# A feed-forward and state-space block on one core: a static row of 320 expert slots, with the down projection in three fp32r passes

## The chip, the core and the metric

One NeuronCore of one Trainium2 chip runs the whole program. The metric is device time in microseconds (us), lower is better, the median of several executions. TensorE, VectorE, ScalarE, GpSimd and SyncE are written PE, DVE, ACT, POOL and SP, as in the rows of the profile.

## What is computed

Eight sequences of 512 tokens with 128 features, all in float32, go through a mixture of experts, a state-space layer (the mixer) and the same mixture of experts again:

```python
x = L0_attn_u
x = x + 0.5 * _L0_ffn_ref(_layernorm(x), router_w, router_b, w1, b1, w2, b2, sw1, sb1, sw2, sb2)
x = x + _L0_attn_ref(_layernorm(x), W_in, conv_w, conv_b, dt_bias, A_log, D_param, norm_w, W_out)
x = x + 0.5 * _L0_ffn_ref(_layernorm(x), router_w, ...)

# _L0_ffn_ref
probs = softmax(xf @ router_w + router_b); tw, ti = top_k(probs, 8); tw = tw / sum(tw)
for e in range(64):                       # every expert on every token
    h = silu(xf @ w1[e] + b1[e]) @ w2[e] + b2[e]          # 128 -> 32 -> 128
    acc += (weight of e for the token, 0 if not among its 8) * h
shared = sum over 2 of silu(xf @ sw1 + sb1) @ sw2 + sb2   # 128 -> 256 -> 128

# _L0_attn_ref
z, xBC, dt = split(u @ W_in.T); xBC = silu(causal depthwise conv of 4 taps)
state = state * exp(dt * A) + dt * x * B;  y = state * C + D * x      # 4 heads of 64, state of 128
out = rmsnorm(y * silu(z)) * norm_w @ W_out.T
```

## The kernel before, in words

**Blocks and slots.** Four experts of 32 hidden columns make one routed block of 128, so 64 experts are 16 routed blocks; the two shared experts are 4 more. One feed-forward of one sequence is a run of 20 blocks (`BLOCKS`), shared ones first, and 8 sequences times 2 feed-forwards are 16 runs, 320 blocks. The time axis of the code is the slot: in a slot each engine issues one block's work and whatever the tables assign to that slot.

**One block** goes through the engines like this. PE computes `up` (L582 to L584): three fp32r matmuls of 128 by 128 weights on 512 columns, for the hi and lo parts of the weights `w1` and of the normed input `xn`, into one of three PSUM banks `up_ps`. ACT applies Silu with the bias (L854). For a routed block DVE multiplies the bank by the tile `gates` into `hidden` (L1084); for a shared block ACT writes `hidden` itself. PE then computes `down` (L596), one float32 matmul of W2's block on `hidden`, which shows as two MATMUL records, and adds it up in the bank `acc_ps`; it is issued `LAG` = 3 slots after the block's `up`. `hidden` is a ring of `RING` = 5. The matmul of the biases b2 (L593) opens each run's sum.

**Gates.** A run's 512 by 64 expert weights are transposed on PE (`cwT`), copied by ACT to `weights`, written to device memory by 4 DMAs of SP (L540, `gate_rows`), and read back for each routed block by 4 DMAs (L553) that spread each expert's row over 32 partitions of `gates`, a ring of `GATE_RING` = 4: SP waits until the block four before has been gated, and issues the next four.

**Router.** Ahead of a run its input is normed (DVE statistics, POOL's power for the root), transposed (`r_xnT`, L605), multiplied by the router weights (L627, four float32 matmuls of 64 columns, eight records), and goes through softmax, top 8 (DVE, POOL) and `cwq` (POOL, L1138). ACT makes `xn_hi` (L792) and POOL `xn_lo` = `r_xT` - `xn_hi` (L1144), the operands of `up`. The block `ffn_y` (ACT L845, PE L605, DVE L1095) closes a run and adds it to `x`.

**Mixer.** One sequence's state-space layer is spread over some 40 slots: transposes, six fills of three fp32r passes each, the convolution taps on DVE (L1034), `dt` with its exponentials (`exps`, ACT), four seg matmuls (L681) with four Exp on ACT (`decays`, L770 to L780), and from slot 20 on four tiles, one every four slots, each with `tok` (L690, L827), `dx_after`, `dx`, `skip` on POOL (L1167 to L1172), `cb_mask` and `mix` on DVE (L997, L1000), `main` (L716 to L726), `y` (DVE), `yT` and `out` (L707). Around each group of exponentials ACT loads a table for Exp and one for Silu.

**Order.** `iterations` walks i from -2 to 8. An iteration has 2 * `BLOCKS` = 40 slots: the first feed-forward of sequence i + 1 (slots 0 to 19), the second one of sequence i - 1 (slots 20 to 39), the mixer of sequence i, and the routers of sequences i + 2 and i - 1 with one shared softmax. The tables `AT` and `AT_END` give each step its slot. Iterations 2 to 5 are a hardware loop (`Fori`), the others are written out. Where a feed-forward is missing (its sequence does not exist), its 20 slots hold no block: this is so in iterations 0 and 7, each of which has one run and one mixer, and in -1 and 8. Iteration -2 holds only the first router.

**Start.** `prepare_phase` issues 23 DMAs (the whole input x as one DMA, L114), transposes the mixer's weights on PE, and ends with a barrier at which SP waits for x (L137). Then ACT and DVE split W1 in one piece each (L840, L1076).

## Time and profile before

| what | value |
|---|---|
| device time, median of 3 runs | 818.11 us (816.52 to 819.85) |
| profiled execution, device time | 815.43 us |
| its span, first to last instruction | 813.7 us |
| mean granted clock of PE | 0.982 of full speed |
| busy: PE, DVE, ACT, POOL | 749.5, 454.3, 419.1, 216.8 us |
| DMA | 77.16 MB, 95 GB/s mean |

Busy times are sums over the whole span; a matmul's record is longer than its share of the array, since the next one starts inside it, so the step of PE is read from the starts of successive rows. Idle time of an engine is put down to what ended it. The profiled execution is 1.7 us longer than its span and 2.7 us under the median of the three runs.

### The profile page before, as it was taken

The numbers are of one execution on the slowest core, as the hardware profiler recorded it, in microseconds if no ns is written. First come the engines' busy times: TensorE is split into PE (matmuls) and PEld (weight loads), VectorE is DVE, ScalarE is ACT, GpSimd is POOL, SyncE is SP. The second block draws the span as 40 slices with busy tenths as digits, with TensorE's granted clock in tenths as the row PEclk, the third lists the DMA queues.
The fourth block names the chain that finished last, engine by engine and source line by source line (L and its number), as shares of the span: only waits on it lengthen the run. The fifth ranks groups of instructions, "written<-read, shape, count | busy, mean of one in ns | idle before, by whom it ended". The sixth has DMA issues, their size and how long they took to land.

```text
span 813.7 us, 11865 instructions
## 1 busy us (share of the span) xinstructions
PE 749.5 (92%) x3102; PEld 494.6 (61%) x3102; DVE 454.3 (56%) x1221; ACT 419.1 (52%) x712; POOL 216.8 (27%) x368
## 2 busy tenths in 40 slices
PE   1397997899999999999999999999999999799796
PEld 1363665666767666666767666666766666567452
DVE  0434556675666556574656656574646557737323
ACT  1453583476444844476444844476445843654432
POOL 1302026214420352114320352024310432432200
PEclk9999999999999999999999999999999999799799
DMA  8143430332433234332434244332434242024043
GB/s 217 52 126 82 115 99 8 91 94 70 123 103 104 66 110 124 92 100 68 124 96 109 59 121 122 85 100 69 122 89 122 54 126 83 13 68 135 25 124 103
DMA packets 61695, 77.16 MB, mean 95 GB/s; under 512 B 18424, under 2 KB 26328, under 8 KB 61656
## 3 DMA queue, kind: packets, MB, share of 16 engines
q1 hardware_dynamic: 60660, 76.49, 34.4%
q8 instruction: 16, 0.26, 0.1%
q10 hardware_dynamic: 868, 0.19, 0.1%
q14 instruction: 23, 0.19, 0.1%
q0 software_dynamic: 128, 0.03, 0.0%
HBM read 72.44 MB, written 4.19 MB: 94 GB/s over the span
## 4 chain that ended last, share of the span: by engine, by line
PE 78%; SPq 6%; DVE 4%; ACT 3%; issue 3%; POOL 2%; DMA 2%; DVEq 0%; POOLq 0%; ACTq 0%
PE acc_ps L596 29%; PE up_ps L582 8%; PE up_ps L583 8%; PE up_ps L584 8%; SPq L553 6%; PE d_ps L726 3%; PE c_ps L681 2%; PE c_ps L627 2%; PE acc_ps L593 2%; PE b_ps L605 2%; PE a_ps L707 2%; PE c_ps L605 1%; DMA gates<-gate_rows 1%; PE d_ps L721 1%; PE c_ps L690 1%
## 5 line engine op out<-in xcount | busy, mean ns | idle before, releaser
L596 PE MATMUL acc_ps<-hidden,w 128*128 128x512 f32 x640 | 329.1, 597 | 3.6 <-DVE hidden L1084 3.5
L1084 DVE TENSOR_TENSOR hidden<-up_ps,gates 128x512 f32<-128x512 f32 x256 | 176.2, 690 | 260.5 <-ACT up_ps L854 203.1
L854 ACT ACTIVATE up_ps<-up_ps,cols 128x512 f32<-128x512 f32 x256 | 168.8, 662 | 255.8 <-PE up_ps L584 255.6
L582 PE MATMUL up_ps<-xn_hi,w_hi 128*128 128x512 f32 x320 | 238.7, 746 | 2.1 <-POOL xn_lo L1144 0.8
L596 PEld LDWEIGHTS acc_ps<-hidden,w 128*128 128x128 f32 x640 | 110.4, 190 | 37.0 <-DVE hidden L1084 11.3
L583 PE MATMUL up_ps<-xn_lo,w_hi 128*128 128x512 f32 x320 | 128.5, 401 | 0.0
L584 PE MATMUL up_ps<-xn_hi,w_lo 128*128 128x512 f32 x320 | 128.1, 400 | 0.0
L582 PEld LDWEIGHTS up_ps<-xn_hi,w_hi 128*128 128x128 f32 x320 | 61.8, 193 | 87.0 <-issue 53.2
L583 PEld LDWEIGHTS up_ps<-xn_lo,w_hi 128*128 128x128 f32 x320 | 62.0, 194 | 63.5 <-issue 62.1
L584 PEld LDWEIGHTS up_ps<-xn_hi,w_lo 128*128 128x128 f32 x320 | 61.3, 191 | 14.8
L854 ACT ACTIVATE hidden<-up_ps,cols 128x512 f32<-128x512 f32 x64 | 43.8, 688 | 32.6 <-PE up_ps L584 30.8
L1124 POOL TENSOR_TENSOR logits_sb<-logits_sb,peak 128x256 f32<-128x256 f32 (+1 forms) x11 | 8.9, 810 | 174.1 <-DVE peak L914 174.1
L1153 POOL TENSOR_TENSOR seg_rhs<-dA,upto 128x512 f32<-128x512 f32 x32 | 32.3, 1042 | 59.4 <-DVE dA L964 59.4
L1167 POOL TENSOR_TENSOR dx_after<-tok,dt_after 128x256 f32<-128x256 f32 x24 | 15.1, 627 | 102.8 <-ACT tok L827 102.8
L726 PEld LDWEIGHTS d_ps<-dx,mix 128*128 128x128 f32 x256 | 33.4, 193 | 7.0 <-issue 5.4
L1034 DVE SCALAR_TENSOR_TENSOR gate_chan<-a_ps,conv_w,gate_chan 128x511 f32<-128x511 f32 (+2 forms) x48 | 35.7, 744 | 2.2 <-ACT gate_chan L814 1.6
L726 PE MATMUL d_ps<-dx,mix 128*128 128x64 f32 x256 | 32.9, 272 | 3.5 <-DVE mix L1000 3.2
L1170 POOL TENSOR_TENSOR dx<-tok,dt 128x256 f32<-128x256 f32 x32 | 21.8, 680 | 30.9 <-ACT tok L827 30.9
L1186 POOL TENSOR_SCALAR mean_sq<-sum_sq 128x1 f32<-128x1 f32 x32 | 6.3, 197 | 81.8 <-ACT square L834 81.6
L1000 DVE TENSOR_TENSOR mix<-seg,cb_mask 128x512 f32<-128x512 f32 x32 | 25.7, 804 | 1.1
L1144 POOL TENSOR_TENSOR xn_lo<-r_xT,xn_hi 128x512 fp32r<-128x512 f32 x16 | 20.7, 1292 | 10.5 <-ACT xn_hi L792 10.5
L827 ACT ACTIVATE tok<-c_ps 128x512 f32<-128x512 f32 x32 | 18.9, 591 | 8.6 <-PE c_ps L691 8.6
(183 smaller groups left out, 1077.7 us busy)
## 6 DMA issues: line engine op xcount, KB each, us to landing
gates<-gate_rows SPq DMA_DIRECT2D x1024, 64.0 KB, 2.0
gate_rows<-weights SPq DMA_DIRECT2D x64, 32.0 KB, 1.7
out_x<-x_res SPq DMA_DIRECT2D x8, 256.0 KB, 2.6
prep_win<-in_W_in SPq DMA_DIRECT2D x1, 384.0 KB
hidden<-in_sw SPq DMA_DIRECT2D x1, 256.0 KB, 8.9
w<-in_sw SPq DMA_DIRECT2D x1, 256.0 KB, 6.6
prep_wout_raw<-in_W_out ACTq DMA_DIRECT2D x1, 128.0 KB
b2q<-in_b POOLq DMA_DIRECT2D x4, 8.0 KB, 5.0
```

The costliest lines, as they stand in the source:

```text
L553: sp.dma_start(gates[q * HE:(q + 1) * HE, slot, :], m.gate_rows[side, q, j:j + 1, :].to_broadcast([HE, SEQ])).then_inc(s[f"gate_in{slot}"] ...
L582: nc.tensor.matmul(o, wh, xn_hi[:, side, :], start=True, stop=False)
L583: nc.tensor.matmul(o, wh, xn_lo[:, side, :], start=False, stop=False)
L584: nc.tensor.matmul(o, wl, xn_hi[:, side, :], start=False, stop=True).then_inc(s["up_ready"].sem, 1)
L596: nc.tensor.matmul(acc_ps[:, :], m.w2[:, j * P:(j + 1) * P], hidden[:, n % RING, :], start=False, stop=k == BLOCKS - 1).then_inc(s["down_d ...
L605: last = nc.tensor.transpose(o[:, t * P:(t + 1) * P], tile, m.ident[:, :])
L726: last = nc.tensor.matmul(d_ps[:, h * HD:(h + 1) * HD], mix[:, t % 2, h, :], dx[:, t % 2, h * HD:(h + 1) * HD], start=True, stop=True)
L854: nc.scalar.activation(o if routed(it, n) else hidden[:, n % RING, :], o, ACT.Silu, bias=m.cols[:, j:j + 1]).then_inc(s["silu_done"].sem, 1)
L1000: nc.vector.tensor_tensor(mix[:, t % 2, :, :], seg[:, t, :, :], cb_mask[:, t % 2, :].unsqueeze(1).to_broadcast([P, NH, P]), ALU.mult).then ...
L1034: nc.vector.scalar_tensor_tensor(chan[:, f - 2, back:], ps[:, 0:SEQ - back], m.conv_w[:, f - 2, TAPS - 1 - back:TAPS - back], chan[:, f - ...
L1084: nc.vector.tensor_tensor(hidden[:, n % RING, :], up_ps[k % UP_BANKS][:, :], gates[:, slot, :], ALU.mult).then_inc(s["gated"].sem, 1)
L1153: nc.gpsimd.tensor_tensor(seg_rhs[:, t, :, :], dA[:, t, :].unsqueeze(2).to_broadcast([P, NH, P]), m.upto[:, :].unsqueeze(1).to_broadcast([ ...
```

## The change

The program is written anew around one table. What differs:

- **One row of slots.** `RUNS` lists the 16 runs, first and second feed-forwards mixed, and slot n holds block n % 20 of run n // 20, for 320 slots without a gap, with `LEAD` = 20 slots ahead and `TAIL` = 16 behind. The mixer of sequence b has its slot 0 at 30 + 30 b (`anchor`), so the eight mixers lie between slots 27 and 280. Every engine's program is written out in full, with no hardware loop. Each run has a router of its own (`RT`), with its own softmax: its Exp stands 9 slots ahead of the run, with a table load ahead of it and one behind.
- **Down in three fp32r passes.** ACT copies the finished `hidden` of a block to `h_hi` (fp32r) one slot later; `h_lo` = `hidden` - `h_hi` is made by POOL for routed blocks and by DVE for shared ones. PE's `down` is then w2_hi by h_hi, w2_lo by h_hi, w2_hi by h_lo. W2 is split in five chunks during the first slots. `LAG` is 5 (6 for a run's first block), `RING` (of `h_hi` and `h_lo`) 7, `hidden` a ring of `HIDDEN` = 4, which DVE and ACT may fill only when the `h_lo` of four blocks before is done.
- **Start.** The host packs the inputs into six arrays (x with 512 contiguous floats per partition and sequence), and unpacks the output. SP loads the first sequence, W1 in two pieces, W2, the second sequence, W_in and the rest of x, in this order; there is no transposing of weights, no barrier, and W1 is split in five chunks. `xn_lo` is made right behind the transpose, ahead of `cwq` on POOL. The b2 matmul comes behind a run's fifth block.

The computation is otherwise the same: the same blocks, the same gate DMAs (16 runs of 4 + 64), the same mixer steps at nearly the same slots of their own.

```diff
-RING = 5
-UP_BANKS = 3
-GATE_RING = 4
-LAG = 3
+RING = 7
+UP_BANKS = 3
+GATE_RING = 4
+LAG = 5
+HIDDEN = 4
...
-ORDER = [("shared", ROUTED + e) for e in range(SHARED)] + [("routed", e) for e in range(ROUTED)]
+RUNS = [(0, 0), (0, 1), (0, 2), (0, 3), (0, 4), (1, 0), (1, 1), (0, 5), (1, 2), (0, 6), (0, 7),
+        (1, 3), (1, 4), (1, 5), (1, 6), (1, 7)]
+RUN_OF = {run: r for r, run in enumerate(RUNS)}
+SLOTS = BLOCKS * len(RUNS)
+SSM_FIRST, SSM_EVERY = 30, 30
+LEAD, TAIL = 20, 16
...
+RT = dict(stats=-17, moments=-17, rstd=-16, xn=-15, xnT=-13, logits=-11, peak=-11, shifted=-10, exp=-9,
+          top=-7, rest=-7, top_probs=-6, cwq=-5, cwT=-3, rows_out=0,
+          ffn_y=BLOCKS + LAG, ffn_yT=BLOCKS + LAG + 1, store=BLOCKS + LAG + 5)
...
+WT = dict(hi=[-15, -13, -13, -9, -9], lo=[-14, -12, -12, -8, -8], mixer=9, mixer_lo=10,
+          w2_hi=[-2, 0, 2, 4, 6], w2_lo=[-1, 1, 3, 5, 7])
+LO_ENGINE = ["dve", "dve", "pool", "dve", "pool"]
+W2_LO_ENGINE = ["dve", "pool", "dve", "pool", "dve"]
...
-                def down(it, n):
-                    k, i, side = it.block(n)
-                    j = ORDER[k][1]
-                    if k == 0:
-                        pe.wait_ge(*done(s[f"weights{side}"], it.ffn_batch(side)))
-                        pe.wait_ge(*done(s["ffn_y"], it.run(side) - 1))
-                        nc.tensor.matmul(acc_ps[:, :], m.b2q[:, :], weights[:, side, :],
-                                         start=True, stop=False)
-                    pe.wait_ge(*activated(it, n))
-                    nc.tensor.matmul(acc_ps[:, :], m.w2[:, j * P:(j + 1) * P], hidden[:, n % RING, :],
-                                     start=False, stop=k == BLOCKS - 1).then_inc(s["down_done"].sem, 1)
+    def down(n):
+        r, k = n // BLOCKS, block_of(n)
+        if n < BLOCKS and k % W1_CHUNK == 0:
+            c = k // W1_CHUNK
+            pe.wait_ge(*done(s[f"w2_lo_{W2_LO_ENGINE[c]}"], W2_LO_ENGINE[:c].count(W2_LO_ENGINE[c])))
+        if k == 0:
+            pe.wait_ge(*done(s["ffn_y"], r - 1))
+        pe.wait_ge(*lo_done(s, n))
+        wh, wl = m.w2_hi[:, k * P:(k + 1) * P], m.w2_lo[:, k * P:(k + 1) * P]
+        nc.tensor.matmul(m.acc_ps[:, :], wh, m.h_hi[:, n % RING, :], start=k == 0, stop=False)
+        nc.tensor.matmul(m.acc_ps[:, :], wl, m.h_hi[:, n % RING, :], start=False, stop=False)
+        nc.tensor.matmul(m.acc_ps[:, :], wh, m.h_lo[:, n % RING, :], start=False, stop=k == BLOCKS - 1
+                         ).then_inc(s["down_done"], 1)
+        if k == SHARED:
+            pe.wait_ge(*done(s["weights"], r))
+            nc.tensor.matmul(m.acc_ps[:, :], m.b2q, m.weights[:, r % 2, :], start=False, stop=False)
...
-                        o = up_ps[k % UP_BANKS][:, :]
-                        if not routed(it, n):
-                            act.wait_ge(*done(s["down_done"], i - RING))
-                        act.wait_ge(*done(s["up_ready"], i))
-                        nc.scalar.activation(o if routed(it, n) else hidden[:, n % RING, :], o, ACT.Silu,
-                                             bias=m.cols[:, j:j + 1]).then_inc(s["silu_done"].sem, 1)
+    def block(n):
+        o = m.up_ps[n % UP_BANKS][:, :]
+        if not is_routed(n):
+            act.wait_ge(*lo_done(s, n - HIDDEN))
+        act.wait_ge(*done(s["up_ready"], n))
+        if n == 0:
+            act.wait_ge(s["small_in"], 16)
+        nc.scalar.activation(o if is_routed(n) else m.hidden[:, n % HIDDEN, :], o, ACT.Silu,
+                             bias=m.small[:, C_B1 + block_of(n):C_B1 + block_of(n) + 1]
+                             ).then_inc(s["silu_done"], 1)
...
+    def h_hi(n):
+        act.wait_ge(*done(s["down_done"], n - RING))
+        if is_routed(n):
+            act.wait_ge(*done(s["gated"], nth_routed(n)))
+        else:
+            act.wait_ge(*done(s["silu_done"], n))
+        nc.scalar.activation(m.h_hi[:, n % RING, :], m.hidden[:, n % HIDDEN, :], ACT.Copy).then_inc(s["h_hi"], 1)
...
-                    if routed(it, n):
-                        k, i, _ = it.block(n)
-                        slot, landed = it.gate_slot(n)
-                        dve.wait_ge(*done(s["down_done"], i - RING))
-                        dve.wait_ge(s[f"gate_in{slot}"].sem, landed)
-                        dve.wait_ge(*done(s["silu_done"], i))
-                        nc.vector.tensor_tensor(hidden[:, n % RING, :], up_ps[k % UP_BANKS][:, :],
-                                                gates[:, slot, :], ALU.mult).then_inc(s["gated"].sem, 1)
+    def gated(n):
+        g = nth_routed(n)
+        dve.wait_ge(*lo_done(s, n - HIDDEN))
+        dve.wait_ge(s[f"gate_in{g % GATE_RING}"], (g // GATE_RING + 1) * EPB * 16)
+        dve.wait_ge(*done(s["silu_done"], n))
+        nc.vector.tensor_tensor(m.hidden[:, n % HIDDEN, :], m.up_ps[n % UP_BANKS][:, :],
+                                m.gates[:, g % GATE_RING, :], ALU.mult).then_inc(s["gated"], 1)
...
+    def h_lo(n):
+        dve.wait_ge(*done(s["h_hi"], n))
+        nc.vector.tensor_tensor(m.h_lo[:, n % RING, :], m.hidden[:, n % HIDDEN, :],
+                                m.h_hi[:, n % RING, :].bitcast(F32), ALU.subtract).then_inc(s["h_lo_dve"], 1)
...
+    def h_lo(n):
+        pool.wait_ge(*done(s["h_hi"], n))
+        nc.gpsimd.tensor_tensor(m.h_lo[:, n % RING, :], m.hidden[:, n % HIDDEN, :],
+                                m.h_hi[:, n % RING, :].bitcast(F32), ALU.subtract).then_inc(s["h_lo_pool"], 1)
...
-        with nc.Block() as block:
-            @block.sync
-            def _(sp):
-                sp.dma_start(win[:, :, :], a["W_in"][0:(2 + CB) * P, :].rearrange("(b p) d -> p b d", p=P)
-                             ).then_inc(s["win_in"].sem, 16)
-                sp.dma_start(win_dt[:, :], a["W_in"][(2 + CB) * P:, :]).then_inc(s["win_in"].sem, 16)
-                sp.dma_start(m.x[:, :].rearrange("p (t d) -> p t d", d=D),
-                             a["u"].rearrange("b (t p) d -> p (b t) d", p=P)).then_inc(s["x_in"].sem, 16)
+    sp.dma_start(m.x[:, 0, :], a["x"][:, 0, :]).then_inc(s["x0_in"], 16)
+    sp.dma_start(m.w1_raw[:, 0:SHARED * P], a["w1"][:, 0:SHARED * P]).then_inc(s["w1_shared_in"], 16)
+    sp.dma_start(m.w1_raw[:, SHARED * P:], a["w1"][:, SHARED * P:]).then_inc(s["w1_routed_in"], 16)
+    sp.dma_start(m.w2_raw, a["w2"]).then_inc(s["w2_in"], 16)
+    sp.dma_start(m.x[:, 1, :], a["x"][:, 1, :]).then_inc(s["x1_in"], 16)
+    sp.dma_start(m.win_raw, a["win"]).then_inc(s["win_in"], 16)
+    sp.dma_start(m.x[:, 2:, :], a["x"][:, 2:, :]).then_inc(s["x_in"], 16)
```

**PE, a routed slot without other work (before, then the change).** `up_ps` rows are the up projection, `acc_ps` rows the down projection of the block three slots (now five) back.

```order
L596 MATMUL acc_ps<-hidden,w 128x512
L582 MATMUL up_ps<-xn_hi,w_hi 128x512
L583 MATMUL up_ps<-xn_lo,w_hi 128x512
L584 MATMUL up_ps<-xn_hi,w_lo 128x512
L596 MATMUL acc_ps<-hidden,w 128x512
```

```order
L359 MATMUL up_ps<-xn_hi,w_hi 128x512
L360 MATMUL up_ps<-xn_lo,w_hi 128x512
L361 MATMUL up_ps<-xn_hi,w_lo 128x512
L372 MATMUL acc_ps<-h_hi,w_hi 128x512
L373 MATMUL acc_ps<-h_hi,w_lo 128x512
L374 MATMUL acc_ps<-h_lo,w_hi 128x512
L359 MATMUL up_ps<-xn_hi,w_hi 128x512
```

One float32 matmul, which the trace records as two, has become three fp32r matmuls, with a weight load each; up is as it was.

**POOL, the first two tiles of a mixer (before, then the change).** `tok`, `dt`, `state` are the mixer's, `probs`, `cwq`, `logits` the router's.

```order
L1167 TENSOR_TENSOR dx_after<-tok,dt_after 128x256
L1170 TENSOR_TENSOR dx<-tok,dt 128x256
L1172 TENSOR_TENSOR skip<-tok,rows 128x256
L1132 TENSOR_TENSOR probs<-probs,rest 128x256
L1144 TENSOR_TENSOR xn_lo<-r_xT,xn_hi 128x512
L1167 TENSOR_TENSOR dx_after<-tok,dt_after 128x256
L1170 TENSOR_TENSOR dx<-tok,dt 128x256
L1172 TENSOR_TENSOR skip<-tok,rows 128x256
L1178 TENSOR_TENSOR state_dec<-state,decay 128x256
L1138 TENSOR_TENSOR cwq<-probs,top_inv 128x4x16 x4
L1186 TENSOR_SCALAR mean_sq<-sum_sq 128x1
L1189 TENSOR_TENSOR inv_rms<-mean_sq,minus_half 128x1
```

```order
L979 TENSOR_TENSOR h_lo<-hidden,h_hi 128x512
L956 TENSOR_TENSOR dx_after<-tok,dt_after 128x256
L958 TENSOR_TENSOR dx<-tok,dt 128x256
L960 TENSOR_TENSOR skip<-tok,rows 128x256
L921 TENSOR_TENSOR logits<-logits,peak 128x256
L979 TENSOR_TENSOR h_lo<-hidden,h_hi 128x512 x4
L956 TENSOR_TENSOR dx_after<-tok,dt_after 128x256
L958 TENSOR_TENSOR dx<-tok,dt 128x256
L960 TENSOR_TENSOR skip<-tok,rows 128x256
L926 TENSOR_TENSOR probs<-probs,rest 128x256
L979 TENSOR_TENSOR h_lo<-hidden,h_hi 128x512
L965 TENSOR_TENSOR state_dec<-state,decay 128x256
```

Between the same mixer steps POOL now has a subtraction of 128 by 512 for each routed block, in the order of the slots, and steps of the mixer and the router stand behind it.

**ACT, from a mixer's decays on (the change).** `up_ps`, `hidden` rows are Silu of blocks.

```order
L564 ACT_TABLE_LOAD
L566 ACTIVATE decay<-b_ps 128x48
L571 ACTIVATE seg<-c_ps 128x512
L571 ACTIVATE seg<-d_ps 128x512
L571 ACTIVATE seg<-a_ps 128x512
L571 ACTIVATE seg<-c_ps 128x512
L573 ACT_TABLE_LOAD
L524 ACTIVATE up_ps<-up_ps,small 128x512
L618 ACTIVATE h_hi<-hidden 128x512
L524 ACTIVATE up_ps<-up_ps,small 128x512
L618 ACTIVATE h_hi<-hidden 128x512
L602 ACTIVATE tok<-c_ps 128x512
```

Each slot now has a Silu and, behind it, the copy `h_hi` of the block before; over the program there are 64 table loads where 39 were.

## Rows read from the trace of the kernel before

**Rows 1.** The page: busy time, and what the DMA engines moved in 40 slices

```profile
PE 749.5 (92%) x3102; PEld 494.6 (61%) x3102; DVE 454.3 (56%) x1221; ACT 419.1 (52%) x712; POOL 216.8 (27%) x368
...
GB/s 217 52 126 82 115 99 8 91 94 70 123 103 104 66 110 124 92 100 68 124 96 109 59 121 122 85 100 69 122 89 122 54 126 83 13 68 135 25 124 103
```

**Rows 2.** PE's timeline, a plain slot: start us, us, what

```profile
43.88 1.02 PE L596 MATMUL acc_ps<-hidden,w 128*128 128x512 f32 x2
...
44.97 0.40 PE L583 MATMUL up_ps<-xn_lo,w_hi 128*128 128x512 f32 x1
...
45.44 1.02 PE L596 MATMUL acc_ps<-hidden,w 128*128 128x512 f32 x2
```

**Rows 3.** The chain of work, the same step in two neighbouring iterations: start us, us

```profile
349.91 1.73 PE c_ps L627 x16
...
440.92 1.73 PE c_ps L627 x16
```

**Rows 4.** Busy time per engine over that iteration, granted clock, DMA

```profile
349.91:440.92 91.01, 90.24 (x389) 60.43 (x388) 55.47 (x151) 50.25 (x87) 26.18 (x43) 1.00 0.36 98
```

**Rows 5.** PE's timeline, four transposes of a router and what follows them

```profile
50.10 0.60 PE L605 MATMUL d_ps<-ident,r_xn 128*128 128x128 f32 x4
50.54 1.02 PE L596 MATMUL acc_ps<-hidden,w 128*128 128x512 f32 x2
```

**Rows 6.** SP's queue in the first run: start us, us, gate DMAs

```profile
40.77 31.12 SPq L553 DMA_DIRECT2D gates<-gate_rows  x64
```

**Rows 7.** SP's queue in the last run: start us, us, gate DMAs

```profile
775.25 24.77 SPq L553 DMA_DIRECT2D gates<-gate_rows  x53
```

**Rows 8.** All DMA issues by line: KB each, us to landing

```profile
gates<-gate_rows SPq DMA_DIRECT2D x1024, 64.0 KB, 2.0
```

**Rows 9.** The timeline of the start: first small loads, and the first router

```profile
4.74 0.66 PE L198 MATMUL prep_ps<-ident,prep_win 128*128 128x128 f32 x2 [4.74 <-DMA prep_win_dt<-in_W_in]
...
20.53 0.87 DVE L889 BATCH_NORM_STATS2 r_stats<-x_res 128x6 f32<-128x128 f32 x4 [4.90 <-PEq L108]
...
26.20 0.60 ACT L788 ACTIVATE r_xT<-d_ps 128x512 f32<-128x512 f32 x1 [3.36 <-PE d_ps L605]
...
36.70 0.78 PE L582 MATMUL up_ps<-xn_hi,w_hi 128*128 128x512 f32 x1
```

**Rows 10.** PE's timeline, the last down projection

```profile
807.58 1.13 PE L596 MATMUL acc_ps<-hidden,w 128*128 128x512 f32 x2 [0.76 <-DVE hidden L1084]
```

**Rows 11.** Groups of instructions: count | busy us, mean ns | idle before

```profile
L1144 POOL TENSOR_TENSOR xn_lo<-r_xT,xn_hi 128x512 fp32r<-128x512 f32 x16 | 20.7, 1292 | 10.5 <-ACT xn_hi L792 10.5
...
L820 ACT ACTIVATE gate_chan<-gate_chan 128x512 f32<-128x512 f32 x32 | 20.1, 629 | 3.4 <-DVE gate_chan L1034 3.4
```

**Rows 12.** ACT's timeline, the table load behind a mixer's decays

```profile
191.21 1.28 ACT L780 ACT_TABLE_LOAD   x1
192.51 0.66 ACT L854 ACTIVATE up_ps<-up_ps,cols 128x512 f32<-128x512 f32 x1
193.09 0.59 ACT L796 ACTIVATE weights<-b_ps 128x512 f32<-128x512 f32 x1
```

**Rows 13.** PE's timeline, first matmul of two successive mixer tiles

```profile
393.00 0.49 PE L690 MATMUL c_ps<-ident,gate_chan 128*128 128x128 f32 x3
...
402.64 0.49 PE L690 MATMUL c_ps<-ident,gate_chan 128*128 128x128 f32 x3
```

**Rows 14.** Busy time per engine between those two tiles, granted clock, DMA

```profile
393.00:402.64 9.64, 9.64 (x49) 6.99 (x48) 5.79 (x13) 4.34 (x9) 3.06 (x6) 1.00 0.37 104
```

**Rows 15.** POOL and DVE at one moment, start us, us

```profile
127.06 1.31 POOL L1144 TENSOR_TENSOR xn_lo<-r_xT,xn_hi 128x512 fp32r<-128x512 f32 x1
127.28 1.63 DVE L1000 TENSOR_TENSOR mix<-seg,cb_mask 128x512 f32<-128x512 f32 x1
```

**Rows 16.** Lines 1000 and 1172, all instructions: count, shortest, median, longest ns

```profile
L1000 DVE TENSOR_TENSOR mix<-seg,cb_mask x32: 691/692/1634, 127.3 to 746.0; 128x512 f32<-128x512 f32 x32
L1172 POOL TENSOR_TENSOR skip<-tok,rows x32: 608/615/1058, 125.4 to 743.7; 128x256 f32<-128x256 f32 x32
```

1805 lines of the change are left out of this document (826 added, 979 removed).

## The prediction

> **What bounds the kernel now.** I read the page first, then PE's timeline, then the chain of waits, and last the queues. PE is busy for 92% of the span, ACT and DVE for about half, POOL for 27% [rows 1]. A plain slot lasts 1.56 us from down to down; two fp32r passes take 0.47, one 0.233, so the float32 down is 1.56 - 3 x 0.233 = 0.86 us of PE [rows 2]. The same router step comes back after 91.01 us, once per iteration of 40 slots [rows 3]; PE is busy for 90.24 us of it at full clock, while DVE has 55.47, ACT 50.25 and POOL 26.18 [rows 4]. So in the middle of the program PE alone sets the pace. Of the 91.0 us, 40 x 1.557 = 62.3 is blocks and 28.7 the rest: one mixer and the router work of two runs. A run's router has three groups of four transposes at 0.44 us [rows 5], the logits (twice as many records, 0.83) and a bias matmul of a down's form, 0.86: 3.0 together. A mixer is then 28.7 - 6.0 = 22.7 us of PE.
>
> At the ends PE is not the bound. In the first run SP issues 64 gate DMAs in 31.12 us without a pause, 1.95 us per routed block [rows 6], in the last run 53 in 24.77, 1.87 per block [rows 7], and they land 2.0 us later [rows 8]: where no mixer stretches the slots, SP's queue is slower than PE. The first up projection starts at 36.70 us; its router starts at 20.53, behind the barrier for x, while a small load had landed by 4.74 [rows 9]. The last down starts at 807.58, so 6.1 us of the span of 813.7 follow it [rows 10].
>
> Check: 320 x 1.557 + 8 x 22.7 + 16 x 3.0 + 36.7 = 764.5; the missing 49 us are the stretches with one run in 40 slots, SP's pace, the last router and the tail.
>
> **The change, part by part.**
>
> *Down in three passes.* 3 x 0.233 = 0.70 instead of 0.86 us, so 1.40 per slot. The passes have the shape of those of up, so I take their pace, weight loads included. 320 x 0.158 = 51 us less for PE. Bounds: nothing gained if they cost what the float32 matmul does, 51 at most.
>
> *One row.* Blocks without holes: idle time goes, PE's work doesn't. I sum by stages of slots.
>
> *Start.* The first sequence is one transfer of 256 KB, first in SP's queue; I let it land as the early load did, by 4.7 us. From the statistics to the copy `r_xT` took 5.7 us (20.53 to 26.20) and from there to the first up 10.5 [rows 9], of which one `xn_lo` on POOL, 1.29 us [rows 11], now comes earlier. That alone would give 19.6. But ACT splits W1's second chunk ahead of `r_xT`, and that needs 1.9 MB, 8.6 us at the 217 GB/s of the first slice [rows 1] and a start of 2: about 11 instead of 10.4. With a little more for the chunks on DVE and POOL, **the first up is at 21 us** (19 to 25).
>
> *Slots 0 to 39*, next to no mixer: SP is the bound. `gate_rows` is out and landed 4 us behind the weights, the first gates 4 us later, at 29; fifteen more blocks at 1.95 give 58; 3.6 us for the next `gate_rows` and 31.1 for 16 blocks give 93. PE runs up to three blocks ahead of the gates, so slot 40 starts at about **90 us**, where PE's own work would give 21 + 40 x 1.40 + 9 = 86.
>
> *Slots 40 to 279*, eight mixers in units of 30 slots: 30 x 1.40 + 22.7 + 1.5 x 3.0 = 69.2 us of PE each; 8 x 69.2 less the 3 us of the first mixer that lie earlier: **551 us**. The other engines, per unit:
> - ACT: a Silu's record is 0.66 us but the next starts 0.58 behind it [rows 12]. The window's 50.25 us less 40 Silus is 27.0 for a mixer and two runs [rows 4]. Now 30 Silus, 30 copies from SBUF (0.63 us by record [rows 11], 0.55 by step), 27.0 - 1.4 for half a run, and three more table loads of 1.28 [rows 12]: 63 us. It fits, at 91%.
> - POOL: 24 subtractions, the nearest row being `xn_lo`, the same operation and shapes, 1.29 us [rows 11]: 31. With 26.18 - 2.6 for half a run [rows 4]: 55.
> - SP: 1.5 x 35 = 52. It fits.
>
> *Losses there.* The stretch of tiles is tight. PE had 9.64 us for four slots [rows 13], now 9.64 - 4 x 0.158 = 9.0. POOL had 3.06 there [rows 14]; with 3.2 subtractions (4.1) and about 1.0 of router it has 8.2. And it is not alone: `mix` of DVE, two operands from SBUF, started 0.22 us into an `xn_lo` and took 1.63 us, ending 0.54 behind it, as if it had waited for its end [rows 15], where its median is 0.69; `skip` of POOL takes up to 1.06 instead of 0.61 [rows 16]. DVE's instructions of that kind (`cb_mask`, `mix`, two of `y`, `h_lo` of shared blocks) come to some 2.3 us per four slots, by the 0.69 of a full tile. One after the other that is 10.5 us against 9.0: 1.5 x 4 tiles = 6 us per unit. The 14 other slots have room (some 22 against 33 us), and `h_lo` may be two slots late before `down`, or `gated` four blocks on, waits. So part is absorbed: I take **3 us per unit, 24 in all**, between 0 and 6.4 (51 in all, below). With `h_lo` late, `gated` is late next, and then the bank for up.
>
> The Trainium skill (GPSIMD Engine Reference, "Specifications") says that POOL shares its SBUF interfaces with DVE, with contention from DVE instructions with two SBUF inputs. The trace agrees in the rows just named. Without that rule the loss would be 0, by it up to the 6 us per unit.
>
> *Slots 280 to 319*, no mixer: the first eight at 1.40, twelve at SP's pace, 34, and 33 for the last run, which starts with four shared blocks: **67 us** (PE's own 62).
>
> *Tail*: 6.1, and ahead of it copy 0.6 and subtraction 1.3: **8 us**.
>
> **The sum:** 21 + 69 + 551 + 24 + 67 + 8 = **740 us** of span. The profiled execution was 1.7 us above its span and the median of the runs 2.7 above that: **744 us** as a median, 9% less than 818.1. The parts: 51 from the passes, 16 from the start, some 31 from holes filled, 24 lost again.
>
> **The rivals.**
> - *No loss.* The lags absorb every collision: 716 of span, **720 us**. For it: half of each unit has room. Against: collisions are there already with POOL at 29% of an iteration, and it will be at 80%.
> - *POOL becomes the bound.* Each subtraction waits for a whole `mix`: 1.29 + 0.69 = 1.98 us, 24 x 0.69 = 16.6 more per unit, 55 + 16.6 + 4 for its other steps = 75.6 against 69.2: 8 x 6.4 = 51, **771 us**. For it: both rows of contention. Against: DVE has only some 21 such instructions per unit.
> - *Slower than before.* The same place, heavier: in POOL's queue the mixer's steps stand behind `h_lo`, and `h_lo` behind the mixer's waits for ACT, and each such wait holds `down` and `gated`. The change loses when a unit lasts over 69.2 + (814 - 716) / 8 = 81.5 us, that is when a subtraction costs POOL (81.5 - 24 - 4) / 24 = 2.2 us in place of 1.29, waits included. At 2.3 a unit is 83.2: 8 x 14.0 = 112, **832 us**. For it: nothing in the trace shows POOL at such a load. Against: only 0.45 us was ever added to an operation there.
> - *Table loads cost more than they show.* 64 loads instead of 39. In the trace a load takes 1.28 us and Silu follows 0.02 later [rows 12]. If each cost that much once more, ACT's unit would be 63 + 7 x 1.28 = 72, and the Silu behind a mixer's two loads 2.6 us later: 4 us per unit on top of the forecast, **776 us**. The row speaks against it. The Trainium skill (ScalarE: Activation LUTs, "What ACT_TABLE_LOAD costs") states a drain of about 1.38 us beside the 1.28 for each switch.
> - *The passes don't come cheaper.* fp32r passes behind each other into one bank at 0.29 us: down stays at 0.86, 744 + 51 = **795 us**. Against: up does the same at 0.233.
>
> **How the numbers follow.** Forecast 0.50, no loss 0.12, POOL the bound 0.23, table loads 0.04, passes 0.05, slower 0.06. The range from 719 to 777 takes in all but the last two; of the others some falls out at its ends, since start, gate pace and losses add up to some 10 us either way. A measurement of this kernel can tell 0.5% from no change. Faster by more: 0.93; within: 0.01; slower: 0.06.
>
> **What would show it.** Right: PE's plain slot at 1.40 us, first up at 19 to 25 us, slots of 1.9 us in the first and last two runs with DVE waiting for `gates`, units of 30 slots at 69 to 76 us in which PE waits a few us for `hidden` or `h_lo`, `h_lo` on POOL at 1.3 to 1.5 us and `mix` well over 0.69. Wrong: a granted clock below full in the middle, `h_lo` near 2 us, ACT without a pause in the tiles, or a start bound by loads.

## The result, and the profile after

The change takes 959.4 us (median of 4 runs, 956.95 to 961.34) against 817.3 before (816.27 to 819.85): **1.173 times as long, interval 1.169 to 1.178**. The forecast was 744 us, faster; the measured time lies outside the range and on the other side. The profiled execution spans 959.5 us.

The page of the changed kernel: busy time of each engine, the granted clock of TensorE in 40 slices, and the chain that ended last.

```profile
PE 762.2 (79%) x3408; PEld 591.2 (62%) x3408; DVE 585.2 (61%) x1300; ACT 618.2 (64%) x1069; POOL 557.0 (58%) x638
...
PEclk9899979897989799999897999997979999999898
...
PE 34%; DVE 24%; ACT 16%; POOL 12%; issue 10%; SPq 1%; DMA 1%; DVEq 0%; POOLq 0%; ACTq 0%
```

Before, PE was busy for 92% and nothing else near it [rows 1]. Now nobody is: PE 79%, the others 58 to 64%. The chain is spread over four engines, which is what a pipeline looks like whose engines wait for each other in turn, and in 12 of 40 slices the granted clock is under nine tenths.

The stages, from the first up projections of each run on PE's timeline (us of span):

| stage | predicted | measured |
|---|---|---|
| start to first up | 21 | 20.7 |
| slots 0 to 39 | 69 | 83.3 (20.7 to 104.0) |
| slots 40 to 279 | 575 (8 x 69, and 24 of losses) | 769.9 (104.0 to 873.9) |
| slots 280 to 319 and tail | 75 | 85.6 (873.9 to 959.5) |

The start came out, and so did the plain slot. PE's timeline, start us and us; 403.56 to 404.96 is 1.40 us, as forecast:

```profile
20.69 0.78 PE L359 MATMUL up_ps<-xn_hi,w_hi 128*128 128x512 f32 x1
...
403.56 0.40 PE L359 MATMUL up_ps<-xn_hi,w_hi 128*128 128x512 f32 x1
...
404.96 0.39 PE L359 MATMUL up_ps<-xn_hi,w_hi 128*128 128x512 f32 x1
```

Of the 219 us too many, 195 lie in the eight mixers' stretch. Two of its units (60 slots), with the columns of [rows 4]:

```profile
557.11:751.67 194.56, 155.42 (x712) 121.02 (x710) 124.20 (x273) 124.07 (x218) 112.03 (x132) 0.90 0.25 69
```

A unit lasts 97.3 us instead of 72. PE's work was put at 69.2; it is busy for 77.7, which is the same work at a granted clock of 0.90 in place of 1.00 [rows 4], and idle for 19.6. So 8.5 us per unit are slower matmuls and 19.6 are waits, where the forecast had 3.

The groups of instructions that matter (busy us, mean ns | idle of the engine ahead of them, and what ended it):

```profile
L979 POOL TENSOR_TENSOR h_lo<-hidden,h_hi 128x512 fp32r<-128x512 f32 x256 | 329.6, 1292 | 236.9 <-ACT h_hi L618 235.8
L674 DVE TENSOR_TENSOR hidden<-up_ps,gates 128x512 f32<-128x512 f32 x256 | 174.0, 686 | 259.4 <-ACT up_ps L524 247.7
L618 ACT ACTIVATE h_hi<-hidden 128x512 fp32r<-128x512 f32 x320 | 200.8, 627 | 98.2 <-DVE hidden L674 97.5
...
L359 PE MATMUL up_ps<-xn_hi,w_hi 128*128 128x512 f32 x320 | 145.1, 454 | 33.0 <-DVE hidden L674 32.0
L372 PE MATMUL acc_ps<-h_hi,w_hi 128*128 128x512 f32 x320 | 154.6, 483 | 2.3 <-POOL h_lo L979 2.3
...
L341 PE MATMUL b_ps<-ident,r_xn 128*128 128x128 f32 x64 | 14.8, 374 | 58.7 <-DVEq L728 46.2
```

The subtraction takes 1292 ns and the copy 627, where [rows 11] gave 1292 and 629, and `down` waits 2.3 us in all for `h_lo`. The operations of the split cost what they should and come in time for their own reader. What is late is everything that stands behind them: POOL waits 236 us at the head of its slots for ACT's copy, ACT 98 us for DVE's gating ahead of its copies, and PE waits for bank b, handed over by the add behind a late DVE (L728), for the gated bank of up, and for POOL's `cwq` (us, times, longest; 11.3 us in the first experiment's kernel):

```profile
PE b_ps L341 <- POOL cwq L932: 27.5, 13, 6.3
```

One slot shows how. First up of slot 207 at 641.34 us, of slot 208 at 649.48: 8.14 us. The changed kernel's timeline (rows of the chain of causes alone):

```profile
641.23 1.39 POOL L907 TENSOR_TENSOR r_rstd<-r_var,minus_half 128x4 f32<-128x4 f32 x1
...
642.59 1.26 POOL L979 TENSOR_TENSOR h_lo<-hidden,h_hi 128x512 fp32r<-128x512 f32 x1
642.65 3.32 DVE L698 TENSOR_SCALAR r_xn<-x_res,r_moments,r_rstd 128x128 f32<-128x128 f32 x4 [0.91 <-POOL r_rstd L907]
...
644.38 1.26 POOL L979 TENSOR_TENSOR h_lo<-hidden,h_hi 128x512 fp32r<-128x512 f32 x1
645.90 0.68 DVE L674 TENSOR_TENSOR hidden<-up_ps,gates 128x512 f32<-128x512 f32 x1
646.50 0.68 DVE L726 TENSOR_TENSOR x_res<-b_ps,x_res 128x512 f32<-128x512 f32 x1
...
647.28 1.11 PE L341 MATMUL b_ps<-ident,r_xn 128*128 128x128 f32 x4 [3.38 <-DVEq L728]
...
648.05 0.78 PE L372 MATMUL acc_ps<-h_hi,w_hi 128*128 128x512 f32 x1
```

And the same slot in the kernel of the first experiment below, which has no copy and no subtraction; there it lasts 3.95 us:

```profile
516.10 1.04 POOL L903 TENSOR_TENSOR r_rstd<-r_var,minus_half 128x4 f32<-128x4 f32 x1
...
517.17 1.40 DVE L696 TENSOR_SCALAR r_xn<-x_res,r_moments,r_rstd 128x128 f32<-128x128 f32 x4 [0.18 <-POOL r_rstd L903]
...
518.50 0.68 DVE L672 TENSOR_TENSOR h_hi<-up_ps,gates 128x512 fp32r<-128x512 f32 x1
519.10 0.68 DVE L724 TENSOR_TENSOR x_res<-b_ps,x_res 128x512 f32<-128x512 f32 x1
...
519.89 0.66 PE L341 MATMUL b_ps<-ident,r_xn 128*128 128x128 f32 x4 [0.19 <-DVEq L726]
...
520.30 0.48 PE L372 MATMUL acc_ps<-h_hi,w_hi 128*128 128x512 f32 x1
```

With the split, POOL's power `r_rstd` starts 0.11 us ahead of the slot's first up instead of 1.03 (that up is at 517.13), and takes 1.39 us instead of 1.04. DVE's four `r_xn` wait for it, and take 3.32 us instead of 1.40 while POOL subtracts beside them; gating and the add of ffn_y stand behind them in DVE's queue; the router's transposes wait for the bank that this add releases; PE has nothing to do for 3.38 us instead of 0.19, and after it a matmul record takes 0.78 us instead of 0.48. The granted clock (the column behind POOL's) says why: 1.00 ahead of the gap, and 0.50, the lower of its two levels (1.2 and 2.4 GHz), right behind it.

```profile
641.34:643.00 1.66, 1.66 (x10) 1.42 (x8) 0.75 (x2) 1.29 (x4) 1.66 (x2) 1.00 0.53 144
...
647.28:649.48 2.20, 2.20 (x8) 1.91 (x9) 1.89 (x5) 1.06 (x3) 1.94 (x3) 0.50 0.45 129
```

`r_xn` over the whole run, shortest, median, longest ns, before and after:

```profile
L876 DVE TENSOR_SCALAR r_xn<-x_res,r_moments,r_rstd x64: 336/342/350, 23.8 to 761.5; 128x128 f32<-128x128 f32 x32, 128x128 f32 x32
```

```profile
L698 DVE TENSOR_SCALAR r_xn<-x_res,r_moments,r_rstd x64: 332/968/1312, 7.3 to 886.8; 128x128 f32<-128x128 f32 x64
```

### The profile page after: what moved, and what is told of

The parts are those of the page before. It is cut to its first block, busy times and chain, and to the rows that moved or that the text cites. A ratio compares the mean times of both kernels' runs of the same rounds, so it can differ in the third digit from the quotient of the medians.

```text
span 959.5 us, 12200 instructions
## 1 busy us (share of the span) xinstructions
PE 762.2 (79%) x3408; PEld 591.2 (62%) x3408; DVE 585.2 (61%) x1300; ACT 618.2 (64%) x1069; POOL 557.0 (58%) x638
## 4 chain that ended last, share of the span: by engine, by line
PE 34%; DVE 24%; ACT 16%; POOL 12%; issue 10%; SPq 1%; DMA 1%; DVEq 0%; POOLq 0%; ACTq 0%
POOL h_lo L979 5%; DVE r_xn L698 4%; ACT h_hi L618 4%; DVE hidden L674 4%; PE acc_ps L372 4%; PE acc_ps L373 4%; PE acc_ps L374 3%; PE up_ps L359 3%; PE up_ps L360 3%; PE up_ps L361 3%; PE b_ps L341 3%; ACT up_ps L524 3%; DVE xn L744 2%; PE c_ps L455 2%; DVE h_lo L860 2%
## 5 line engine op out<-in xcount | busy, mean ns | idle before, releaser
L979 POOL TENSOR_TENSOR h_lo<-hidden,h_hi 128x512 fp32r<-128x512 f32 x256 | 329.6, 1292 | 236.9 <-ACT h_hi L618 235.8
L618 ACT ACTIVATE h_hi<-hidden 128x512 fp32r<-128x512 f32 x320 | 200.8, 627 | 98.2 <-DVE hidden L674 97.5
L524 ACT ACTIVATE up_ps<-up_ps,small 128x512 f32<-128x512 f32 x256 | 168.8, 659 | 102.5 <-PE up_ps L361 101.1
L359 PE MATMUL up_ps<-xn_hi,w_hi 128*128 128x512 f32 x320 | 145.1, 454 | 33.0 <-DVE hidden L674 32.0
L372 PE MATMUL acc_ps<-h_hi,w_hi 128*128 128x512 f32 x320 | 154.6, 483 | 2.3 <-POOL h_lo L979 2.3
L373 PE MATMUL acc_ps<-h_hi,w_lo 128*128 128x512 f32 x320 | 135.4, 423 | 0.0
L374 PE MATMUL acc_ps<-h_lo,w_hi 128*128 128x512 f32 x320 | 134.5, 420 | 0.0
L372 PEld LDWEIGHTS acc_ps<-h_hi,w_hi 128*128 128x128 f32 x320 | 66.5, 208 | 15.4 <-POOL h_lo L979 4.3
L374 PEld LDWEIGHTS acc_ps<-h_lo,w_hi 128*128 128x128 f32 x320 | 65.5, 205 | 16.3
L373 PEld LDWEIGHTS acc_ps<-h_hi,w_lo 128*128 128x128 f32 x320 | 66.1, 206 | 10.3 <-issue 2.9
L341 PE MATMUL b_ps<-ident,r_xn 128*128 128x128 f32 x64 | 14.8, 374 | 58.7 <-DVEq L728 46.2
L698 DVE TENSOR_SCALAR r_xn<-x_res,r_moments,r_rstd 128x128 f32<-128x128 f32 x64 | 48.7, 821 | 5.1 <-POOL r_rstd L907 5.1
```

The source lines that it names most:

```text
L359: nc.tensor.matmul(o, wh, m.xn_hi[:, r % 2, :], start=True, stop=False)
L372: nc.tensor.matmul(m.acc_ps[:, :], wh, m.h_hi[:, n % RING, :], start=k == 0, stop=False)
L373: nc.tensor.matmul(m.acc_ps[:, :], wl, m.h_hi[:, n % RING, :], start=False, stop=False)
L374: nc.tensor.matmul(m.acc_ps[:, :], wh, m.h_lo[:, n % RING, :], start=False, stop=k == BLOCKS - 1).then_inc(s["down_done"], 1)
L524: nc.scalar.activation(o if is_routed(n) else m.hidden[:, n % HIDDEN, :], o, ACT.Silu, bias=m.small[:, C_B1 + block_of(n):C_B1 + block_of( ...
L618: nc.scalar.activation(m.h_hi[:, n % RING, :], m.hidden[:, n % HIDDEN, :], ACT.Copy).then_inc(s["h_hi"], 1)
```

## The experiments

Theory 1: the split's own operations delay the in-order queues. Theory 2: the slot table hands banks over too tightly. Theory 3: ACT's table loads. Each kernel is compared with the kernel before on the same chip (there 817.8 to 820.5 us), so a difference between batches is good to some 3 us.

**Take the split away, whole and in halves.** In all four the down projection waits for the writer of its operand. The first three leave out the lo part of the gated rows: the third pass reads `h_hi` again, or zeros (`e_sub_only`).

```diff
# e_nosplit: Silu and gating write h_hi (fp32r) themselves
-nc.vector.tensor_tensor(m.hidden[:, n % HIDDEN, :], m.up_ps[...], m.gates[...], ALU.mult)
+nc.vector.tensor_tensor(m.h_hi[:, n % RING, :], m.up_ps[...], m.gates[...], ALU.mult)
-            h_hi(n - 1)
-            h_lo(n - 1)
-nc.tensor.matmul(m.acc_ps[:, :], wh, m.h_lo[:, n % RING, :], ...)
+nc.tensor.matmul(m.acc_ps[:, :], wh, m.h_hi[:, n % RING, :], ...)
# e_copy_only: h_hi(n - 1) stays; e_sub_only: h_lo(n - 1) stays, h_hi - h_hi
# e_fp32: one float32 matmul of w2 and hidden instead of the three passes
```

> The static row with its three fp32r down passes, but the gated rows are written once, as fp32r, by DVE or ACT; the copy h_hi on ACT and the subtraction h_lo on POOL and DVE are gone, and the third pass reads h_hi (the lo part of the gated rows is left out). PE's work is that of the change. Theory 1 (the split's steps on ACT, POOL and DVE make Silu, gating and the router late): most of the 143 us go, 740 to 790 us. Theory 2 (the slot table itself is too tight, above all bank b, which the sum of a run gives up one slot before the next router's transposes need it): the time stays above 880 us.

> As the change with the copy h_hi on ACT, without any subtraction (the third pass reads h_hi; the lo part of the gated rows is left out). If POOL's queue and the port that it shares with DVE are the cause, this gives back most of what the run without both gives back (then 760 to 810 us), and r_xn on DVE falls from 0.82 to 0.35 us. If ACT is the cause, it stays within 30 us of the change, 930 us and more.

> As the change with the subtractions on POOL (routed) and DVE (shared), without the copy on ACT: gating and Silu write h_hi, and h_lo is h_hi minus h_hi, so zeros (the lo part is left out). If ACT's load and its table loads are the cause, 760 to 810 us; if POOL and the shared port are, 900 us and more, with r_xn still above 0.7 us.

> The static row and its start with the float32 down of the kernel before: no split of the gated rows or of W2, one matmul of 0.86 us per block. The row alone, by the sum of the prediction: 744 + 51 - 24 = 771 us if the table holds (theory 1); above 850 us if the table itself is too tight (theory 2), since PE is slower by only 0.16 us per slot.

Measured: no split **778.2** (0.950, 0.944 to 0.956), copy alone 814.9 (0.995), subtraction alone 862.1 (1.053), float32 down 805.5 (0.983, 0.978 to 0.989). So the copy costs 37 us, the subtractions 84, both 181: 60 more than their sum. Neither half fell into a range expected of it: the copy was to give 760 to 810 us or over 930, the subtraction 760 to 810 or over 900. And the 84 is low for the real subtraction, since one that reads the same tile twice takes 1074 ns instead of 1292 (273.0 us of POOL instead of 329.6). Without the split the stages last 70 (slots 0 to 39), 610 and 76 us against the 69, 575 and 75 predicted. What is left there is the table's own loss. Two of its units on the same stretch of slots:

```profile
445.44:603.33 157.89, 147.15 (x712) 116.87 (x710) 99.61 (x261) 94.11 (x158) 49.31 (x84) 0.94 0.34 85
```

78.9 us per unit: 69.2 of work, 4.4 of clock, 5.4 of waits. Over the span PE is busy for 702.7 us with the same 3408 matmuls for which the change needs 762.2: of the 181 us, 59.5 are slower matmuls and the rest idle time. And the passes alone are worth 805.5 - 778.2 = 27 us, not 51: from the float32 down to the three passes PE's busy time falls by 36.8 us (739.5 to 702.7), and its idle time grows by 10.6.

**Does it matter which engine subtracts?**

```diff
# e_lo_dve: DVE subtracts for routed blocks too
-        if 0 <= n - 1 < SLOTS and not is_routed(n - 1):
+        if 0 <= n - 1 < SLOTS:
             h_lo(n - 1)
```

> The changed kernel with every subtraction h_lo on DVE instead of on POOL (routed) and DVE (shared); everything else is kept. Theory 1 (the loss comes from the subtractions in POOL's queue and from POOL and DVE slowing each other): without POOL's share r_xn goes back from 821 ns towards 380 and mix from 988 towards 700, a subtraction costs DVE about 0.8 us and nobody waits for POOL's queue. DVE had 585 us of busy time, 64 subtractions in it; with 256 more at 0.7 and some 90 us given back it has about 670 us. It should then gain against 959: 850 to 900 us. Rival (it is the length of the chain, whichever engine holds the subtraction: Silu, gating, copy, subtraction, down): no gain, 940 to 990 us. A second rival, DVE as the new bound, gives over 990 us.

948.8 us (1.157), 11 less. `r_xn` went back to 407 ns in the mean and POOL to 252 us of work, but DVE has 670. Theory 1's gain of 60 to 110 did not come: the load moved, and the queue that is held is now DVE's own. The time lies in the range of the rival (length of the chain, 940 to 990 us).

**What of POOL's share is its queue, and what the traffic?** Kernels in which POOL does something else in the place of its subtraction and for about as long as that of `e_sub_only`, and one with DVE's steps lengthened by hand. In all of them the third pass reads `h_hi`. All but `e_dve2` keep the 64 subtractions of the shared blocks on DVE (48.7 us of it in `e_pow`).

```diff
# e_memset
+nc.gpsimd.memset(<128 x 1170 elements of h_lo>, 0.0)
# e_pow: as long, but 4 elements per partition
+nc.gpsimd.tensor_tensor(m.pad[:, :], m.ones[:, 0:TPB], m.minus_half[:, 0:TPB], ALU.pow)
# e_dve2, on e_nosplit: the tensor_scalars of r_xn and xn once more, into a tile nobody reads
+last = nc.vector.tensor_scalar(m.again[:, t, :], x_of(b, t), m.r_moments[:, p, t, 0:1], ...)
# e_pow_dve2: both. e_copy_pow: the power behind ACT's copy, in the changed kernel
```

> The kernel with the subtraction and without the copy (862 us), but POOL fills 128 x 1170 elements of a buffer with zeros where it subtracted: POOL's queue stays as long (about 1.1 us per routed block, behind the same wait for gated), it reads nothing from SBUF, and nobody waits for the fill but the ring's own order; the third pass reads h_hi. If the loss of 84 us against the kernel without copy and subtraction (778 us) comes from POOL's queue being occupied, so that cwq, rest and the mixer's steps on it come late: 840 to 870 us. If it comes from two engines reading SBUF at once or from down waiting for h_lo: 780 to 800 us, with r_xn of DVE at 380 ns and not 632.

> As the kernel with the fill on POOL (837 us), but in place of the fill a power of 128 x 4 elements, about 1.04 us on POOL by the row of r_rstd and next to nothing of SBUF's traffic; it waits for gated in the same place. If POOL's occupied queue costs the time: 825 to 850 us, with r_xn at 380 ns. If the slowing of DVE by POOL's traffic costs it: 778 to 795 us. In between, the distance from 778 is the queue's share and the rest up to 837 the traffic's.

> The kernel without copy and subtraction (778 us), with the eight tensor_scalar operations of a router's and a mixer's normalisation each done a second time into a tile that nobody reads, ahead of the real ones: 96 more at 0.35 us, 34 us of DVE in all, less than the 58 us that r_xn, xn and cb_mask have grown by in the changed kernel. DVE has 468 us of work in 778. If longer steps there delay gating and the hand-over of bank b (the trace of the change shows PE waiting for the add behind a long r_xn): 795 to 815 us. If DVE's slack takes it up: 778 to 785.

> Both: POOL's queue occupied by powers and DVE's normalisations done twice. If queue and longer DVE steps are the two parts of the subtraction's price and add up, the time is that of e_pow plus what e_dve2 has over 778, and near the 837 to 862 us of the kernels with fill or subtraction. If they feed each other, as copy and subtraction did (181 against 37 + 84), it is 15 us or more above that sum.

> The changed kernel (copy on ACT, 959 us) with the power of 128 x 4 on POOL in place of the subtraction, in the same place behind the copy; the third pass reads h_hi. Compared with the copy alone (815 us): if standing behind the copy in POOL's queue is what feeds on the copy, 890 to 940 us. If the traffic is: 820 to 860 us.

| kernel | us | over 778 |
|---|---|---|
| e_pow (queue held, little traffic) | 813.6 | 35 |
| e_dve2 (DVE's steps 34 us longer in all) | 805.8 | 28 |
| e_pow_dve2 (both) | 851.8 | 74 |
| e_memset (queue held, writes only) | 837.1 | 59 |
| e_sub_only (subtraction of one tile from itself) | 862.1 | 84 |

Holding POOL's queue costs 35 us, DVE's 64 subtractions included, which were not tried by themselves; longer DVE steps alone cost 28; together it is 74, which is 11 above their sum and between the fill and the subtraction. `e_pow` (825 to 850 expected of the queue) and `e_memset` (840 to 870) came out somewhat under their ranges, `e_dve2` inside.

In the kernel with the copy the same edit costs 894.8 - 814.9 = 80 us instead of 35 (the copy-alone figure is from another batch, and the two runs of `e_copy_pow` lie 9.5 us apart). POOL waits 249 us for ACT's copies ahead of its powers, where it waited 161 for DVE's gating. That is 45 of the 60 us of interaction: POOL's steps then stand behind ACT's copy, and that behind DVE's gating. The real subtraction in place of the power costs another 65, against 49 without the copy (862.1 - 813.6). This is not its traffic alone: it is also longer, 329.6 us of POOL in all instead of 264.3.

`e_memset` was meant to take the traffic against DVE away, and under that theory `r_xn` was to take 380 ns; it did not. DVE's `mix` and `r_xn` over the whole kernel with a fill, the kernel with the subtraction, the one with a power, and last `mix` in `e_copy_only`, where POOL subtracts nothing (shortest, median, longest ns):

```profile
L811 DVE TENSOR_TENSOR mix<-seg,cb_mask x32: 691/693/1169, 129.8 to 744.4; 128x512 f32<-128x512 f32 x32
...
L696 DVE TENSOR_SCALAR r_xn<-x_res,r_moments,r_rstd x64: 327/868/2344, 7.4 to 766.2; 128x128 f32<-128x128 f32 x64
```

```profile
L811 DVE TENSOR_TENSOR mix<-seg,cb_mask x32: 691/988/1435, 129.7 to 771.9; 128x512 f32<-128x512 f32 x32
```

```profile
L812 DVE TENSOR_TENSOR mix<-seg,cb_mask x32: 691/692/991, 125.9 to 720.9; 128x512 f32<-128x512 f32 x32
...
L697 DVE TENSOR_SCALAR r_xn<-x_res,r_moments,r_rstd x64: 332/341/1215, 7.4 to 742.1; 128x128 f32<-128x128 f32 x64
```

```profile
L813 DVE TENSOR_TENSOR mix<-seg,cb_mask x32: 691/984/987, 124.0 to 728.2; 128x512 f32<-128x512 f32 x32
```

A `mix` of 984 to 988 ns is thus no work of the subtraction: most stand beside POOL's mixer and router steps (`dx`, `skip`, `logits`), which are there without it. Single rows show what each instruction does to `mix` when it has started shortly before (start us, us; the subtraction, the fill, the power):

```profile
252.68 1.04 POOL L977 TENSOR_TENSOR h_lo<-h_hi 128x512 fp32r<-128x512 f32 x1 [3.64 <-DVE h_hi L672]
252.84 1.43 DVE L811 TENSOR_TENSOR mix<-seg,cb_mask 128x512 f32<-128x512 f32 x1
...
418.04 1.08 POOL L979 MEMSET h_lo<- 128x1170 f32 x1 [3.11 <-DVE h_hi L672]
418.16 0.69 DVE L811 TENSOR_TENSOR mix<-seg,cb_mask 128x512 f32<-128x512 f32 x1
...
399.44 1.01 POOL L980 TENSOR_TENSOR pad<-ones,minus_half 128x4 f32<-128x4 f32 x1 [2.11 <-DVE h_hi L673]
399.52 0.69 DVE L812 TENSOR_TENSOR mix<-seg,cb_mask 128x512 f32<-128x512 f32 x1
```

A POOL instruction that only writes SBUF leaves the two-input `mix` alone (0.69) but not the one-input `r_xn` (868 ns in the median); one that also reads doubles `mix` (1.43); one that hardly touches SBUF slows neither (0.69, and 341 in the median). The Trainium skill (SBUF — State Buffer, "Who interferes with whom") says of the first two that a DVE instruction with two SBUF inputs contends with GpSimd instructions that read SBUF, and not with those that only write it, and that one in a 2-port mode, which `tensor_scalar` can enter, contends with GpSimd in general, the one that comes second being blocked for the whole of the other. The rows of subtraction and fill agree. The power's differ: it holds POOL for 1.04 us, and `r_xn` stays at 341.

**Position in the slot.** A fourth theory, formed after the second batch: the split pins the engines. POOL's and ACT's queues used to run ahead on data alone; now each slot of POOL begins with a wait for ACT, and each of ACT's with one for DVE.

```diff
# e_order: h_hi(n - 1) and h_lo(n - 1) behind mixer() and router() of the slot
# e_lag2:
-            h_hi(n - 1)
+            h_hi(n - 2)
-            h_lo(n - 1)
+            h_lo(n - 2)
# e_order_lag2: both
```

> The changed kernel with the same work in the same slots, but within a slot the copy h_hi on ACT and the subtraction h_lo on POOL and DVE stand behind the mixer's and the router's steps instead of ahead of them. Theory 4 (the split pins the engines: POOL, which waited for data only, now stands at the head of each slot until ACT has copied, and ACT until DVE has gated, so that the mixer's and router's steps behind them come a slot late and PE waits for them): those steps come earlier by the 1.3 to 2 us of a subtraction or copy each, PE's waits for cwq, r_xn and the banks shrink, 880 to 930 us. Theory 1 (occupied time and shared port decide, not the position): within 15 us of 959. Rival: down or the bank of up waits for the later subtraction instead, 970 us or more.

> The changed kernel with copy and subtraction of a block two slots behind its up projection instead of one (down stays five behind). ACT has waited 98 us for the gating just ahead of its copies, POOL 236 us for the copies. Theory 4 (each copy makes ACT wait for the gating of the slot before, and holds the next Silu back): the wait of ACT for gating falls from 98 us to under 30, and the run gains 30 to 80 us, 880 to 930. Theory 1: the same work at the same load, so within 15 us of 959. Rival: the ring of four hidden tiles is then the limit, as gating waits for the subtraction four blocks back: 970 us or more.

> Both of the edits before: copy and subtraction two slots behind, and at the end of the slot. If pinning is the cause (theory 4), both gains together, 850 to 900 us. If the work itself is (theory 1), within 20 us of 959. If the subtractions now come too late for the ring of hidden tiles or for down: over 980 us, with PE waiting for h_lo instead of for hidden.

925.3 (34 less than the change), 950.7 (9 less) and 913.9 us (45 less). Nothing else differs, not an instruction, so the position is a cause. But these moves give back a quarter of the 181 at most, and of the gains expected if it were all, `e_lag2` (880 to 930 us) and `e_order_lag2` (850 to 900) fell short. The copy's waits did fall as said, from 97.5 us to 18.4:

```profile
  DVE hidden L674: 18.4, 21
...
  POOL h_lo L979: 209.3, 92
```

(What ACT waited for ahead of its copies in `e_lag2`, us and times, and who waited for the copies.) POOL still waits 209 us for them, against 236. Freeing ACT of its waits gave 9 us: they were not what held PE. In `e_order_lag2` PE waits 32.5 us for `h_lo` in front of `down`, where it was 2.3, and gating 52.5 us for the `h_lo` of four blocks before: the lag and the ring of `hidden` are used up, so there is little room for moving further.

**Theories 2 and 3.**

```diff
# e_slack: bank b and a get a slot of air
-RT = dict(... xnT=-13, logits=-11, peak=-11, shifted=-10, exp=-9, top=-7, rest=-7, top_probs=-6, cwq=-5, cwT=-3)
+RT = dict(... xnT=-12, logits=-10, peak=-10, shifted=-9, exp=-8, top=-6, rest=-6, top_probs=-5, cwq=-4, cwT=-2)
-MT = dict(... out=28)
+MT = dict(... out=27)
# e_noload: Copy in place of the router's Exp after the first run, without its two loads
-                nc.scalar.preload_act_table(ACT.Exp)
```

> The changed kernel, with the router's steps from the transposes to the combine weights one slot later (xnT 12, logits 10, exp 8, rest 6, cwq 4, cwT 2 slots ahead of the run) and the mixer's copy of its output one slot earlier (27). It takes no work away. Theory 2 (PSUM banks are handed over within a slot: b from the add of ffn_yT to the next run's transposes, a from one mixer's output to the next router): PE's waits of 46 us for the add and 34 us for the output's copy go, 40 to 70 us, so 890 to 920 us. Theory 1 (the steps of the split are late, and these waits only show where it is felt): within 15 us of 959, as the waits turn up elsewhere, or slower by the shorter way to the combine weights.

> The changed kernel without the router's exponential after the first run (a plain copy stands there, so those gate weights are not softmax's), which takes away 31 of the 64 table loads of ACT. If a load costs what it shows, 1.28 us on ACT, which is busy for 64% of the span: 31 x 1.28 = 40 us less on ACT, of which 0 to 20 reach the end, 940 to 959 us. If the loads hold Silu and with it gating, copy and subtraction back while PE has nothing to do (theory 3): 900 to 930 us.

> The kernel without copy and subtraction (778 us), with the router's steps from the transposes to the combine weights one slot later and the mixer's output one slot earlier. PE waits there 11 us for the add of ffn_yT and 14 us for the output's copy ahead of its transposes and matmuls. If these are losses of their own: 755 to 770 us. If they only move to other waits: 774 to 795 us.

> The same move in the kernel with two passes (769 us), where PE waits 19 us for the add and 10 us for the output's copy, and 86 us for the gated bank of up. 745 to 760 us if the hand-overs are losses of their own; 765 to 785 if they are not.

Air at the banks made it worse: 981.6 us, 22 more. The same move without the split gave 784.9 against 778.2, and with two passes 775.4 against 769.4, each from another batch: no gain. Theory 2 falls as I had it. The waits for the add at L728 went (46.2 to 3.1 us ahead of the router's transposes), and others took their place: 20.2 us for the same add ahead of a matmul at L447, 28.1 for `mix`, 37.6 for the state's bank. The wait named where PE stands is where lateness is felt, not where it is made.

In `e_noload` 34 table loads are left of 64; the expectation counted 31 fewer, it is 30. That took 38.7 us off ACT (618.2 to 579.5), 1.29 a load, and 8 off the time (951.0). Theory 3 falls too, and with it the rival of the prediction.

**A version that beats both.** The lo part of the gated rows is left out, and with it copy, subtraction and a pass; W2 keeps both parts. It so computes less than the change and the kernel before, which carry the gated rows whole.

```diff
 nc.tensor.matmul(m.acc_ps[:, :], wh, m.h_hi[:, n % RING, :], start=k == 0, stop=False)
-nc.tensor.matmul(m.acc_ps[:, :], wl, m.h_hi[:, n % RING, :], start=False, stop=False)
-nc.tensor.matmul(m.acc_ps[:, :], wh, m.h_lo[:, n % RING, :], start=False, stop=k == BLOCKS - 1)
+nc.tensor.matmul(m.acc_ps[:, :], wl, m.h_hi[:, n % RING, :], start=False, stop=k == BLOCKS - 1)
```

> The static row with down in two fp32r passes, w2_hi x h_hi and w2_lo x h_hi; the gated rows are written in fp32r by Silu or gating, and their lo part is left out, so there is no copy, no subtraction and a pass less than in the kernel without the split (778 us, three passes). PE's own work is 320 x 0.233 = 75 us less: 703 us if nothing else holds. With the table's losses (about 61 us at 778) growing, as the slots get shorter against the same chains of the other engines: 710 to 740 us. If the other engines' chains set the pace already there: 755 to 778 us.

**769.4 us, 0.940 of before (0.933 to 0.947)**. It missed its 710 to 740 and lies in the range given for the case that the other engines' chains set the pace (755 to 778): a pass less, 0.233 of 1.40 us per slot, brought 9 of the 75 us that PE was spared. DVE ahead of its gatings:

```profile
L671 DVE TENSOR_TENSOR h_hi<-up_ps,gates 128x512 fp32r<-128x512 f32 x256 | 173.8, 687 | 238.9 <-ACT up_ps L523 178.5 <-DMA gates<-gate_rows 35.5 <-PE acc_ps L373 21.6
```

## Why the prediction was wrong

- **Start, plain slot, prices of copy and subtraction: right** (20.7 us, 1.40, 627 and 1292 ns).
- **The step that failed is "Losses there": 3 us per unit, 24 in all.** It is 28.1 per unit (97.3 - 69.2), and over the eight units 195 us more than said (769.9 against 575). I had added busy times within four slots and let lags absorb the rest. By load nothing is full, and the loads were forecast well: per unit ACT is busy for 62 us (63 said) and POOL for 56 (55 said), of 97.3. The time goes where queues are in order and wait for one another within a slot, and a sum of busy times has no term for that. In runs: the copy alone 37 us, POOL's held queue 35 (80 behind a copy, both with DVE's 64 subtractions), position 34 to 45. These overlap and are no sum.
- **The ends.** Slots 0 to 39 took 14 us more than said, and the last part 11. Without the split both are 1 us off, so their forecast by SP's pace stands, and the split's waits came on top.
- **DVE's slowed steps were undercounted.** I listed the operations with two operands from SBUF (`cb_mask`, `mix`, `y`, `h_lo`). `r_xn` and `xn`, a tensor and two scalars per partition, went from 342 to 968 and from 344 to 650 ns in the median, and `r_xn` stands ahead of gating and of the add that releases bank b. No row of before showed it, as `r_xn` there never left 336 to 350 ns. Lengthening those steps by hand costs 28 us. The Trainium skill (GPSIMD Engine Reference, "Specifications") names two kinds of DVE instructions that contend with POOL, those with two SBUF inputs and those in a 2-port mode, and I had used the first and passed over the second.
- **PE's work at full clock.** All 69.2 per unit were priced at clock 1.00, as in [rows 4]. The granted clock fell to 0.90 with the gaps: 8.5 us per unit, 59.5 over the span against the kernel without the split. Of what PE waits, nearly half as much again is paid so. I had listed it as a sign of error and given it no price in any rival.
- **"Blocks without holes": idle time goes.** Only partly. Even without the split the table waits 5.4 us and pays 4.4 of clock per unit, and the passes bring 27 us, not 51. With the float32 down kept, start and row together bring 13 us (818.9 to 805.5) where I had counted 16 and 31; the first up comes 16 us earlier there (20.9 for 36.7), so by these numbers the row itself brought nothing. I took the PE-bound kernel's rule, that what is taken off PE is taken off the time, into a kernel where that had just been given up.
- **The rivals.** The time lies beyond the one called slower (832 us, chance 0.06). Its point of decision, a unit over 81.5 us, was right, and half of its mechanism: the mixer's steps behind `h_lo`, `h_lo` behind ACT. Its price was put on the subtraction, 2.2 us in place of 1.29, waits included. The record stayed at 1.29, and with the 236.9 us of idle time ahead of the 256 it is 2.2, so the sign came true; but by its sum that gives a unit of 81.5 us and not 97.3, for it left out the copy, DVE's `r_xn` and the clock. POOL as the bound (771) did not happen: 58% busy. Table loads (776): 30 fewer brought 8 us, and ACT got shorter by what they show. Passes that come no cheaper (795): the plain slot of 1.40 us rules that out. The chances were too far on one side because "nothing in the trace shows POOL at such a load" was counted against the rival, where it only meant that the trace was silent.

Not settled: in the kernel with the copy, what of the last 65 us (power to real subtraction) is `r_xn`, what the other slowed steps, and what the longer subtraction; what DVE's 64 subtractions cost by themselves; and how much of the table's own loss is which wait, as the one move tried made it longer. That idle time brings the lower clock was read off rows, as 0.50 behind the gap above, and not tried by itself.

## What to carry to other kernels

When a step is added between two engines, count whose queue it stands in and what stands behind it there, before its busy time: 1.9 us of work per block, on ACT and POOL, which had been busy for 52% and 27%, cost 181 us in 320 blocks; each slot then held a chain DVE, ACT, POOL at the head of three in-order queues. Put such a step last in its slot, and at a lag at which the producer is long done, as long as the reader and the ring allow it: here that gave 45 us back. Where the operand can be written in fp32r by the instruction that makes it, and the lo part can be spared, the split need not be made at all: here that gave back 181. And do not price PE's saved time at full clock once the forecast leaves PE idle.

## What was not expected of the hardware

- A `tensor_scalar` of DVE with one tensor operand from SBUF (128 x 128, float32) goes from 342 ns in the median before to 868 in the kernel with a POOL `memset` per block, and to 968 in the changed one with its subtractions. The gating, of the same engine and with an operand in PSUM, keeps its mean: 690 ns before, 686 after.
- A `memset` of POOL under way does not slow a DVE operation with two SBUF inputs (0.69 us), a subtraction does (1.43).
- The power of 128 x 4 elements takes POOL 1.04 us, as long as filling 128 x 1170 (1.08).
